# Gating both halves of the expert outputs on VectorE, with new instruction orders on all engines

**Profile.** How to read it: one execution, slowest core, us unless ns; L and a number is a source line. 1 busy time by engine, 2 the same in 40 slices (tenths; PEclk the granted TensorE clock), 3 DMA queues, 4 the chain that set the end, 5 groups by cost and what they waited for, 6 DMA issues and landing times. The chain is left out here.

```text
span 3104.1 us, 53031 instructions
## 1 busy us (share of the span) xinstructions
PE 2938.0 (95%) x17486; PEld 2049.9 (66%) x17486; DVE 2184.6 (70%) x4152; ACT 1925.5 (62%) x4366; POOL 1835.9 (59%) x2333
## 2 busy tenths in 40 slices
PE   4999999999999999999999999999999978899997
PEld 2566666666666666666666666666677656567674
DVE  7777888877778888777788887777777655235243
ACT  1576666666666666666666666666666743453624
POOL 2466666676666666676766666666666645434320
PEclk7999999999999999999999999999999988899999
DMA  5000001101200011001100110010001011233322
GB/s 171 21 22 23 22 22 33 32 22 27 44 25 22 22 32 33 23 23 37 29 22 22 33 32 22 23 37 29 23 22 40 16 40 43 65 98 104 92 70 87
DMA packets 140046, 124.67 MB, mean 40 GB/s; under 512 B 28662, under 2 KB 122304, under 8 KB 139680
## 3 DMA queue, kind: packets, MB, share of 16 engines
q1 hardware_dynamic: 127312, 88.75, 10.2%
q0 software_dynamic: 10160, 30.17, 3.1%
q10 hardware_dynamic: 2304, 2.36, 0.4%
HBM read 97.47 MB, written 29.28 MB: 41 GB/s over the span
## 5 line engine op out<-in xcount | busy, mean ns | idle before, releaser
L1328 DVE TENSOR_REDUCE m_peaks<-m_ring 128x1 f32<-128x512 f32 x1024 | 636.7, 681 | 96.0 <-PE m_ring L293 95.9
L1060 ACT ACTIVATE m_expA<-m_ring 128x512 f32<-128x512 f32 x1024 | 536.5, 608 | 121.2 <-PE m_ring L366 102.9
L921 POOL TENSOR_TENSOR m_vprod<-m_vprod 128x512 f32<-128x512 f32 x256 | 334.0, 1305 | 452.9 <-DVE m_vprod L1341 328.2
L1031 ACT ACTIVATE m_prob<-m_ring,m_negs 128x512 f32<-128x512 f32 x512 | 350.3, 690 | 286.4 <-DVE m_negs L1376 286.2
L931 POOL TENSOR_TENSOR m_oprod<-m_oprod 128x512 f32<-128x512 f32 x256 | 329.1, 1285 | 260.7 <-ACT m_oprod L1000 257.0
L344 PE MATMUL m_ring<-m_probT,m_vs 128*128 128x256 f32 x2048 | 464.4, 380 | 5.8 <-DVE m_vprod L1341 5.2
L344 PEld LDWEIGHTS m_ring<-m_probT,m_vs 128*128 128x128 f32 x2048 | 386.3, 190 | 68.3 <-issue 13.3
L1366 DVE TENSOR_REDUCE m_negs<-m_ring 128x1 f32<-128x512 f32 x512 | 344.2, 684 | 114.5 <-PE m_ring L99 112.3
L1341 DVE TENSOR_TENSOR m_vprod<-m_ring,m_gate 128x512 f32<-128x512 f32 x512 | 342.2, 686 | 112.1 <-PE m_ring L99 99.5
L1041 ACT ACTIVATE m_probT<-m_ring 128x512 f32<-128x512 f32 x512 | 294.0, 611 | 63.2 <-PE m_ring L332 61.7
L1000 ACT ACTIVATE m_oprod<-m_ring,m_go 128x128 f32<-128x128 f32 x1024 | 291.2, 371 | 34.8 <-PE m_ring L99 23.7
(11 more groups left out here) (320 smaller groups left out, 5515.2 us busy)
## 6 DMA issues: line engine op xcount, KB each, us to landing
m_wraw<-in_v_w SPq DMA_DIRECT2D x32, 512.0 KB, 4.0
m_qf<-q_dram SPq DMA_DIRECT2D x128, 128.0 KB, 2.7
m_wraw<-in_o_w SPq DMA_DIRECT2D x32, 512.0 KB, 4.2
q_dram<-m_kf SPq DMA_DIRECT2D x24, 256.0 KB, 4.3
listed<-in_pad SPq DMA_DIRECT2D x6, 897.0 KB, 12.3
m_xg<-listed SPq DMA_DIRECT2D x39, 138.0 KB, 2.2
m_rows<-answers SPq DMA_DIRECT2D x8, 512.0 KB, 4.2
sums_dram<-m_sumsT ACTq DMA_DIRECT2D x128, 18.0 KB
```

The costliest lines, as they stand in the source:

```text
L921: vchain(pool.tensor_tensor(vprod[:, 0:512], vprod[:, 0:512], vprod[:, 512:1024], ALU.add))
L1031: act.activation(prob[t % 2][:, c * 512:(c + 1) * 512], ring.home["scores", n, t, c][:, :], ACT.Exp, bias=neg[t % 2], accum_out=den[n % 2] ...
L1060: act.activation(expA[hh][:, c * 512:(c + 1) * 512], ring.home["scT", n, k, hh, c][:, :], ACT.Exp)\
L1328: v.tensor_reduce(peaks[:, t, hh, c:c + 1], ring.home["peaks", n, t, hh, c][:, :], AX.X, ALU.max)\
```

**Timings so far.**

| | us |
|---|---|
| median of 3 runs | 3103.05 |
| lowest, highest | 3096.35, 3103.34 |
| the profiled execution: its time | 3106.04 |
| the profiled execution: its span | 3104.1 |
| TensorE (PE) busy | 2938.0 (95%) |
| VectorE (DVE) busy | 2184.6 (70%) |
| ScalarE (ACT) busy | 1925.5 (62%) |
| GpSimd (POOL) busy | 1835.9 (59%) |

**Reference program.**

```
q = einsum('bsd,hpd->bhsp', xn, q_w)       # H = 8 heads of P = 128
k = einsum('bsd,hpd->bhsp', xn, k_w)
xv = einsum('bsd,hedp->bshep', xn, v_w)    # E = 8 experts for each head
v = einsum('bshep,bshe->bhsp', xv, gate_v)
att = softmax(einsum('bhqp,bhkp->bhqk', q, k) * P ** -0.5)
ctx = einsum('bhqk,bhkp->bqhp', att, v)
weighted = ctx[:, :, :, None, :] * gate_o[..., None]
out = einsum('bshep,hepd->bsd', weighted, o_w)
# beside it: attention with 16 heads of 8 and one shared key and value head
x = x + attention(xn) + out
```

**Patch.**

`scale_outputs` of ScalarE is gone. VectorE gets `gate_rest`, which multiplies the upper four experts of a row tile in one operation of 128 x 512, as `gate_outputs` does for the lower four. The order of the calls in one step is new on TensorE, VectorE, ScalarE and GpSimd; the set of calls on TensorE and on GpSimd is the same as before. TensorE takes `turn`, `outputs`, `values`, `scores` and `make_y` in other places. The diff shows TensorE's list in full, and of the other engines the functions that go and come and a few lines of their lists:

```diff
--- before.py
+++ after.py
@@ -489,11 +489,11 @@
                 qk_products()
                 for i in range(-3, N0 + 3):
                     batch_work(i - 3, 0)
+                    turn(i - 1, 3, 1)
                     scores(i - 1, 4, 0)
-                    turn(i - 1, 3, 1)
+                    batch_work(i - 2, 1)
                     scores(i - 1, 4, 1)
                     scores(i - 1, 5, 0)
-                    batch_work(i - 2, 1)
                     scores(i - 1, 5, 1)
                     weigh(i - 1, 0)
                     sum_by_key(i - 1, 3)
@@ -501,9 +501,11 @@
                     scores_by_key(i - 1, 4, 0, 1)
                     scores_by_key(i - 1, 4, 1, 0)
                     scores_by_key(i - 1, 4, 1, 1)
+                    make_y(i, 0)
+                    outputs(i - 2, 7, 0)
                     values(i, 5, 0)
+                    values(i, 5, 1)
                     turn(i - 1, 4, 0)
-                    values(i, 5, 1)
                     turn(i - 1, 4, 1)
                     peak_scores(i, 5, 0, 0)
                     peak_scores(i, 5, 0, 1)
@@ -516,63 +518,63 @@
                     scores_by_key(i - 1, 5, 1, 1)
                     values(i, 6, 0)
                     values(i, 6, 1)
-                    scores(i - 1, 6, 0)
+                    outputs(i - 2, 7, 1)
                     peak_scores(i, 6, 0, 0)
                     peak_scores(i, 6, 0, 1)
                     peak_scores(i, 6, 1, 0)
                     peak_scores(i, 6, 1, 1)
+                    turn(i - 1, 5, 0)
+                    scores(i - 1, 6, 0)
                     scores(i - 1, 6, 1)
                     weigh(i - 1, 1)
+                    turn(i - 1, 5, 1)
+                    peak_scores(i, 7, 0, 0)
+                    peak_scores(i, 7, 0, 1)
+                    peak_scores(i, 7, 1, 0)
+                    peak_scores(i, 7, 1, 1)
+                    sum_by_key(i - 1, 5)
                     scores_by_key(i - 1, 6, 0, 0)
                     scores_by_key(i - 1, 6, 0, 1)
                     scores_by_key(i - 1, 6, 1, 0)
                     scores_by_key(i - 1, 6, 1, 1)
-                    sum_by_key(i - 1, 5)
-                    turn(i - 1, 5, 0)
+                    outputs(i - 1, 0, 0)
+                    scores(i - 1, 7, 0)
+                    turn(i - 1, 6, 0)
+                    scores(i - 1, 7, 1)
+                    outputs(i - 1, 0, 1)
                     values(i, 7, 0)
-                    outputs(i - 1, 0, 0)
                     values(i, 7, 1)
-                    turn(i - 1, 5, 1)
-                    turn(i - 1, 6, 0)
-                    outputs(i - 1, 0, 1)
-                    peak_scores(i, 7, 0, 0)
-                    peak_scores(i, 7, 0, 1)
-                    peak_scores(i, 7, 1, 0)
-                    peak_scores(i, 7, 1, 1)
-                    sum_by_key(i - 1, 6)
                     turn(i - 1, 6, 1)
-                    scores(i - 1, 7, 0)
+                    turn_peaks(i, 0)
                     outputs(i - 1, 1, 0)
-                    scores(i - 1, 7, 1)
+                    turn_peaks(i, 1)
+                    outputs(i - 1, 1, 1)
+                    outputs(i - 1, 2, 0)
+                    scores(i, 0, 0)
+                    outputs(i - 1, 2, 1)
                     batch_work(i - 2, 2)
-                    outputs(i - 1, 1, 1)
-                    scores(i, 0, 0)
                     scores(i, 0, 1)
                     batch_work(i - 2, 3)
                     weigh(i - 1, 2)
+                    turn(i - 1, 7, 0)
+                    turn(i - 1, 7, 1)
+                    sum_by_key(i - 1, 6)
                     scores_by_key(i - 1, 7, 0, 0)
                     scores_by_key(i - 1, 7, 0, 1)
                     scores_by_key(i - 1, 7, 1, 0)
                     scores_by_key(i - 1, 7, 1, 1)
-                    turn(i - 1, 7, 0)
-                    turn(i - 1, 7, 1)
+                    turn(i, 0, 0)
+                    outputs(i - 1, 3, 0)
                     scores(i, 1, 0)
                     scores(i, 1, 1)
-                    turn_peaks(i, 0)
-                    outputs(i - 1, 2, 0)
-                    outputs(i - 1, 2, 1)
-                    turn_peaks(i, 1)
-                    turn(i, 0, 0)
                     values(i + 1, 0, 0)
-                    outputs(i - 1, 3, 0)
+                    outputs(i - 1, 3, 1)
                     scores(i, 2, 0)
                     turn(i, 0, 1)
+                    scores(i, 2, 1)
                     values(i + 1, 0, 1)
-                    scores(i, 2, 1)
-                    outputs(i - 1, 3, 1)
                     weigh(i - 1, 3)
                     turn(i, 1, 0)
-                    turn(i, 1, 1)
                     peak_scores(i + 1, 0, 0, 0)
                     peak_scores(i + 1, 0, 0, 1)
                     peak_scores(i + 1, 0, 1, 0)
@@ -582,26 +584,28 @@
                     scores_by_key(i, 0, 0, 1)
                     scores_by_key(i, 0, 1, 0)
                     scores_by_key(i, 0, 1, 1)
-                    values(i + 1, 1, 0)
-                    values(i + 1, 1, 1)
+                    outputs(i - 1, 4, 0)
                     scores(i, 3, 0)
                     scores(i, 3, 1)
-                    outputs(i - 1, 4, 0)
+                    make_y(i, 1)
+                    turn(i, 1, 1)
+                    values(i + 1, 1, 0)
+                    outputs(i - 1, 4, 1)
+                    outputs(i - 1, 5, 0)
+                    values(i + 1, 1, 1)
+                    outputs(i - 1, 5, 1)
+                    turn(i, 2, 0)
                     peak_scores(i + 1, 1, 0, 0)
                     peak_scores(i + 1, 1, 0, 1)
                     peak_scores(i + 1, 1, 1, 0)
                     peak_scores(i + 1, 1, 1, 1)
                     sum_by_key(i, 0)
-                    make_y(i, 1)
                     scores_by_key(i, 1, 0, 0)
                     scores_by_key(i, 1, 0, 1)
                     scores_by_key(i, 1, 1, 0)
                     scores_by_key(i, 1, 1, 1)
-                    values(i + 1, 2, 0)
-                    values(i + 1, 2, 1)
-                    outputs(i - 1, 4, 1)
-                    outputs(i - 1, 5, 0)
-                    outputs(i - 1, 5, 1)
+                    outputs(i - 1, 6, 0)
+                    outputs(i - 1, 6, 1)
                     peak_scores(i + 1, 2, 0, 0)
                     peak_scores(i + 1, 2, 0, 1)
                     peak_scores(i + 1, 2, 1, 0)
@@ -611,21 +615,14 @@
                     scores_by_key(i, 2, 0, 1)
                     scores_by_key(i, 2, 1, 0)
                     scores_by_key(i, 2, 1, 1)
-                    outputs(i - 1, 6, 0)
+                    values(i + 1, 2, 0)
+                    values(i + 1, 2, 1)
+                    turn(i, 2, 1)
+                    turn(i, 3, 0)
                     peak_scores(i + 1, 3, 0, 0)
                     peak_scores(i + 1, 3, 0, 1)
                     peak_scores(i + 1, 3, 1, 0)
                     peak_scores(i + 1, 3, 1, 1)
-                    turn(i, 2, 0)
-                    outputs(i - 1, 6, 1)
-                    outputs(i - 1, 7, 0)
-                    turn(i, 2, 1)
-                    turn(i, 3, 0)
-                    outputs(i - 1, 7, 1)
-                    peak_scores(i + 1, 4, 0, 0)
-                    peak_scores(i + 1, 4, 0, 1)
-                    peak_scores(i + 1, 4, 1, 0)
-                    peak_scores(i + 1, 4, 1, 1)
                     sum_by_key(i, 2)
                     scores_by_key(i, 3, 0, 0)
                     scores_by_key(i, 3, 0, 1)
@@ -633,7 +630,10 @@
                     scores_by_key(i, 3, 1, 1)
                     values(i + 1, 3, 0)
                     values(i + 1, 3, 1)
-                    make_y(i + 1, 0)
+                    peak_scores(i + 1, 4, 0, 0)
+                    peak_scores(i + 1, 4, 0, 1)
+                    peak_scores(i + 1, 4, 1, 0)
+                    peak_scores(i + 1, 4, 1, 1)
                     values(i + 1, 4, 0)
                     values(i + 1, 4, 1)
 
...
-                def scale_outputs(n, t):
-                    if n not in steps:
-                        return
-                    k = TPB * n + t
-                    act.wait_ge(outputs_made, 2 * k + 2)
-                    act.wait_ge(go_ready, 4 * n + t // 2 + 1)
-                    if k >= 2:
-                        act.wait_ge(x_added, k - 1)
-                    for e in range(4):
-                        last = act.activation(oprod[t % 2][:, 512 + e * D:512 + (e + 1) * D],
-                                              ring.home["outputs", n, t, 1][:, e * D:(e + 1) * D], ACT.Copy,
-                                              scale=go[:, t, 4 + e:5 + e])
-                    last.then_inc(outputs_scaled, 1)
 
...
-                    exps(i + 1, 1, 1, 0)
-                    exps(i + 1, 1, 1, 1)
-                    scale_outputs(i, 4)
-                    scale_outputs(i, 5)
```

(240 more changed lines are left out.)

**Predicted.** The prediction took TensorE to bound the stretch where the change acts; 9 us from fewer runs of products and 1 us of visible idle gave 3103 - 10 = 3093 us, with a range of 3072 to 3113 us.

**Effect.** The kernel now needs 0.96% more time.

The changed kernel takes 3132.83 us (median of 8 runs, 3130.18 to 3136.76), the kernel before 3103.2 us (8 runs, 3096.35 to 3108.87). The ratio is 1.0096, with a 95% interval of 1.0084 to 1.0109: about 30 us slower, where 3093 us was forecast.

A forecast was written before the change was run, and what follows sets the result against it.

The forecast's parts named there:

- TensorE bounds the steady stretch, and VectorE at 86% does not set the end: From 150 to 2400 us TensorE is busy 2229.8 of 2250.0 us; VectorE gains 177 us, reaching about 86%, without setting the end.
- Fewer breaks between runs of three-product groups save about 9 us: TensorE's three-product groups: 16 unbroken runs per step, not 19, save at most 17 us over 32 steps; half counted, 9 us.
- Start and tail I take as unchanged: The parts of the kernel outside the steady stretch were taken to keep their time.
- Of the visible idle I count 1 us: Of about 20 us of TensorE's visible idle from 150 to 2400 us, 1 us was counted as gain.
- The strongest way to the slower side: VectorE, at 86%, evicts later; TensorE loses 0.7 us in each of 32 steps, 22 us more: 3125 us; chance of slower 0.19.
- every step as 75.8 us: Each of the 32 steps was taken to last about 75.8 us, from 844 of 1024 ScalarE gatings in 2000 us.

**Why the prediction was wrong.**

It forecast 3093 us and 10 us of gain; 3132.83 us was measured, 30 us slower and outside the range of 3072 to 3113 us. The strongest slower outcome that it named, 3125 us, lay outside its own range too.

**The main cause.** VectorE's new list computes two sets of output gates and a part of the batch work before it reads a context out of PSUM (`lower_ctx` of the third pair of row tiles). TensorE takes that buffer again seven claims later, in the longest case some 6 us after it began the context, and stands still until the read is done: 12 times, 34.2 us between 150 and 2400 us. With that one readout called two places earlier and nothing else changed, these stops were down to 1.2 us and the kernel took 3096.87 us, 0.24% less than before, where the change as made costs 0.96%. Putting the gates ahead of the readout in the kernel before, with no change of load, cost 0.36% and made TensorE wait for the same readout 16 times, 16.1 us in all, where it had waited twice.

**"TensorE bounds the steady stretch, and VectorE at 86% does not set the end": right as to load, wrong as to order.** With the gating moved and all orders kept, the kernel took 3109.58 us, ratio 1.0011 (1.0002 to 1.0021), though VectorE did the added work in full (78% to 84% busy). The gating as such is nearly free. But an engine that is idle a sixth of the time still set TensorE's pace in 12 places, because of where one call stood in its list.

**"Fewer breaks between runs of three-product groups save about 9 us": a gain is there, about half as large in the steps, and what makes it was not isolated.** A light step with no stop went from 74.3 to 73.9 us, but such steps are the minority. The first and the last product that make a context (L344) bound the 32 steps; in the kernel before, in the changed one, and with the readout moved back they stand at:

```profile
L344 PE MATMUL m_ring<-m_probT,m_vs x2048: 377/379/463, 125.7 to 2516.6; 128*128 128x256 f32 x187
L344 PE MATMUL m_ring<-m_probT,m_vs x2048: 377/379/463, 125.2 to 2552.4; 128*128 128x256 f32 x187
L344 PE MATMUL m_ring<-m_probT,m_vs x2048: 377/379/462, 125.0 to 2510.6; 128*128 128x256 f32 x187
```

That is 2390.9, 2427.2 and 2385.6 us. With the readout early the new orders save 5.3 us in this stretch, and the whole kernel is 0.24% or 7 us faster. The readout's place costs 41.6 us in it in the profiled executions: the stops themselves are some 35 us of that, the lowered clock behind the long ones comes on top (below), and some other waits are shorter with the stops there. No run changed the number of unbroken runs alone, so that this is the source of the gain stays an argument.

**"Start and tail I take as unchanged": nearly.** From the last of those products to the end the kernel before takes 587 us, the changed one and the one with the readout moved back 583 to 584. With that the spans of the profiled executions add up: 3135.8 against 3104.1 us is 31.7 us more, of which the readout's place makes +41.6, the other order in the steps -5.3, and the parts before and behind them -4.6.

**"Of the visible idle I count 1 us" of gain: the step that failed.** The 20 us of idle were taken as a store to win from, and not asked for what kept them so small. TensorE's idle time from 150 to 2400 us became 52.8 us. One thing that kept it small was that this readout stood ahead of the output gates in VectorE's list: with only those two calls put ahead of it in the kernel before, TensorE's idle time went from 20.2 to 29.3 us. Both kernels hold their lists in full (the lines of the diff shown above leave this place out), and following one buffer (written by `weigh`, claimed again seven claims later, free after `lower_ctx`) with the calls that VectorE's list has before its readout would have shown the risk.

**"The strongest way to the slower side: VectorE's load, one wait of 0.7 us in each of 32 steps, 3125 us": the right sign, the wrong reason and shape.** The waits weren't spread: more than half of the steps have none at this place, and steps with batch work have single ones of up to 4.9 us. The forecast took every step as 75.8 us; they last from 74.2 to 81.5 us in the kernel before, and all 12 stops came in steps where VectorE has batch work ahead of the readout. The new orders with the old division of the gating, that is with VectorE as free as before, still took 3127.7 us, ratio 1.0072, with 12 such waits of 26 us in all. So load is the smaller part; its exact share is not known, since ScalarE's gating was put into the new list by hand.

**Two things raised the price of the stops.** First, VectorE waited for GpSimd. An operation of 16 elements a partition (`m_go`, one set of output gates, which stands ahead of the readout) took 2.33 us, and ended with an operation of GpSimd of 2.38 us. With that operation of GpSimd cut in four, the same step had `m_go` at 0.68 us, a stop of 1.1 us in place of 4.9, and the kernel took 15 us less than the changed one. Second, TensorE came back from a long stop at half its clock. After the stop of 4.85 us that ended at 1874.05 us, the granted clock in the next 5 us, and in a stretch after those:

```profile
1874.00:1879.00 5.00, 4.96 (x14) 4.11 (x15) 0.69 (x1) 0.60 (x1) 1.25 (x3) 0.50 0.01 3
1880.00:1885.00 5.00, 5.00 (x26) 4.22 (x25) 4.58 (x8) 2.33 (x7) 0.00 (x0) 1.00 0.00 0
```

At 0.50, that is 1.2 GHz, products start 0.43 us apart, at 1.00 (2.4 GHz) 0.23. The stop of 4.85 us was followed by some 12 products at the slow pace, an estimated 2.4 us more: together about 7.3 of the 7.9 us by which that step is longer than it was (82.1 against 74.2 us). The Trainium skill, "TensorE: Matmul & The Clock Gate", section "What's actually happening", says that the array's clock is gated to 1.2 GHz when the engine has been idle and released by activity. The trace agrees: 0.50 after 4.85 us without work, 1.00 again from 1880 us on, after TensorE had worked since 1874.05.

**What stays open.** Why the new orders make the part behind the last context 4 us shorter was not followed up. Neither was a single wait of 4.9 us that ends near 2087 us, for a `take_peaks` of VectorE, which the kernel with the readout moved back has too (there it ends near 2049 us). The step with it takes 84.3 us in both, where the kernel before takes 81.5. And with the readout moved back it stands ahead of the batch work and of one set of gates at once; the batch work stood ahead of it in the kernel before too, so what each of the two costs in the new order is not known apart.

**What to carry to other kernels.**

Where engines run fixed lists and share a small ring of buffers, follow each buffer from its write to the claim that takes it again, and list what the reader's engine does before its readout; calls that nobody waits for go behind it. Here one call out of place cost 37 us in 3100 (the ratio was 1.0096 with it and 0.9976 without), and moving 177 us of work to a busier engine cost 3. Judge such orders in the heaviest steps, not in the lightest ones: those got faster here.

**What the runs showed of the hardware.**

A VectorE operation with two inputs in SBUF waits for GpSimd's running operation. In the changed kernel `m_go` (128 x 16) takes 0.17 us when it is short and 2.33 us at the longest. Of its 128 executions in the whole trace 107 took over 0.25 us, and each of these ended within 0.05 us of the end of a GpSimd operation. `TENSOR_REDUCE` and `RECIPROCAL` next to it kept their 0.16 and 0.17 us:

```profile
L1369 DVE TENSOR_TENSOR m_go<-m_gate,m_rden x116: 174/504/2333, 157.5 to 2375.2; 128x16 f32<-128x16 f32 x116
```

With GpSimd's longest operation cut in four, the same line reads 174/507/1265:

```profile
L1372 DVE TENSOR_TENSOR m_go<-m_gate,m_rden x118: 174/507/1265, 157.5 to 2386.7; 128x16 f32<-128x16 f32 x118
```

The Trainium skill, "SBUF — State Buffer", section "Who interferes with whom", states this rule: "A DVE instruction with two SBUF inputs contends with a GpSimd instruction that reads SBUF". The two traces agree, with the numbers above. The median did not move (504 and 507 ns), as only one of GpSimd's many operations in a batch was cut; the longest went from 2.33 to 1.27 us.
